# A memory-attention and FP4 feed-forward kernel: the first key weights issued by ScalarE, the first values' weights issued earlier

**Profile.** The page is one execution under the profiler, slowest core; times in us unless marked ns, Lnnn a source line. Parts: engine busy times, 40 slices in busy tenths (PEclk is TensorE's granted clock), DMA queues, the critical chain, the costliest instruction groups (busy, mean ns, idle before and its releaser), DMA issues.

```text
span 281.1 us, 5528 instructions; the slowest of 8 cores (279.0 to 281.1 us)
## 1 busy us (share of the span) xinstructions
PE 269.4 (96%) x2098; PEld 238.7 (85%) x2098; DVE 218.3 (78%) x477; ACT 142.6 (51%) x346; POOL 79.2 (28%) x111
## 2 busy tenths in 40 slices
PE   7899999999899999999999999999999999998993
PEld 7689899999699999888999999989999996775762
DVE  0468996869987785794929989497966889899983
ACT  2687488887846651745262443426344342524430
POOL 4430110110211001052616516272353535320112
PEclk9999999999999999999999999999999999999999
DMA  6869802000000000000000000000000000000002
GB/s 114 215 190 291 282 2 77 0 0 2 0 2 0 2 3 0 2 0 2 0 2 0 2 1 2 2 0 0 2 1 2 1 2 0 2 0 0 3 0 75
DMA packets 8250, 9.04 MB, mean 32 GB/s; under 512 B 1888, under 2 KB 6688, under 8 KB 8224
## 3 DMA queue, kind: packets, MB, share of 16 engines
q1 hardware_dynamic: 8224, 8.69, 11.2%
HBM read 8.17 MB, written 0.52 MB: 31 GB/s over the span
## 4 chain that ended last, share of the span: by engine, by line
PE 70%; DVE 17%; issue 5%; ACT 3%; DMA 2%; POOL 1%; SPq 0%; POOLq 0%; DVEq 0%; ACTq 0%
PE bank L1286 14%; PE bank L1352 8%; PE bank L1319 8%; PE bank L1373 5%; PE bank L1385 5%; PE bank L1302 4%; PE bank L1331 4%; PE bank L1325 4%; PE bank L1422 4%; PE bank L1410 3%; PE bank L1396 3%; DMA W<-L_attn_w_kv 2%; DVE U L1021 2%; PE bank L1439 2%; DVE mom L1005 2%
## 5 line engine op out<-in xcount | busy, mean ns | idle before, releaser
L420 POOL TENSOR_TENSOR W<-U,w 128x512 f32<-128x512 f32 x32 | 41.0, 1280 | 33.7 <-DVE U L1021 33.7
L1021 DVE SCALAR_TENSOR_TENSOR U<-U,gates,mom 128x256 f32<-128x256 f32 x64 | 32.8, 552 | 0.0
L1286 PE MATMUL bank<-wkv_high,cur_high 128*128 128x512 f32 x64 | 28.0, 438 | 1.1 <-DVE wkv_low L799 0.5
L1005 DVE SCALAR_TENSOR_TENSOR mom<-mom,gates,bank 128x256 f32<-128x256 f32 x64 | 27.6, 472 | 0.4 <-PE bank L1422 0.4
L394 POOL CAST cur_high<-yT 128x256 fp32r<-128x256 f32 x10 | 5.4, 542 | 79.2 <-PE bank L1286 55.3
L1286 PE MATMUL bank<-wkv_low,cur_high 128*128 128x512 f32 x64 | 25.3, 395 | 0.0
L1286 PE MATMUL bank<-wkv_high,cur_low 128*128 128x512 f32 x64 | 25.3, 395 | 0.0
L1046 DVE SCALAR_TENSOR_TENSOR dh<-dsl,bank 128x512 f32<-128x512 f32 x12 | 8.2, 687 | 18.3 <-PE bank L1331 18.3
L1439 PE MATMUL bank<-wgu,raw_gate 128*128 128x320 f32 (+1 forms) x64 | 20.7, 464 | 0.6 <-ACT raw_gate L578 0.6
L402 POOL TENSOR_TENSOR vrs<-vss,neghalf 128x4 f32<-128x4 f32 x8 | 8.7, 1086 | 40.9 <-DVE vss L894 40.9
L563 ACT ACTIVATE W<-kk,token_weight 128x128 f32<-128x128 f32 x64 | 20.1, 389 | 0.0
(11 more groups left out here) (193 smaller groups left out, 676.3 us busy)
## 6 DMA issues: line engine op xcount, KB each, us to landing
W<-L_attn_w_kv SPq DMA_DIRECT2D x2, 512.0 KB, 6.8
mom<-L_attn_w_combine SPq DMA_DIRECT2D x1, 1024.0 KB, 12.9
wq<-L_attn_w_q SPq DMA_DIRECT2D x1, 1024.0 KB, 14.2
raw_down<-L_ffn_w_down SPq DMA_DIRECT2D x1, 704.0 KB, 10.8
raw_gate<-L_ffn_w_gate SPq DMA_DIRECT2D x1, 640.0 KB, 6.3
raw_up<-L_ffn_w_up SPq DMA_DIRECT2D x1, 640.0 KB, 8.5
W<-L_attn_w_kv SPq DMA_DIRECT2D x2, 256.0 KB, 6.5
wgu<-window SPq DMA_DIRECT2D x1, 512.0 KB, 5.6
```

The lines of the kernel that those rows point to most:

```text
L420: nc.gpsimd.tensor_tensor(W_v[:, h:h + 2, c, :], u, w01[:, None, :].broadcast_to([P, 2, 2 * DH]), ALU.add).then_inc(pool_W, 1)
L1005: nc.vector.scalar_tensor_tensor(out=mom_v[:, h, :], in0=mom_v[:, h, :], scalar=gates_v[:, h, chunk:chunk + 1], in1=dW_bank[pair][c][:, e ...
L1021: nc.vector.scalar_tensor_tensor(out=u_new, in0=u_old, scalar=gates_v[:, H + h, chunk:chunk + 1], in1=mom_v[:, h, :], op0=ALU.mult, op1=AL ...
L1286: ins = mm(dst[:, :], cur_v[load % 2][x][:, k, :], w[y][:, k, c0:c0 + GW], start=(k == 0 and j == 0), stop=(stop and k == KD - 1 and j == ...
```

**Timings so far.**

| what | value |
|---|---|
| time, median of 3 | 282.84 us (282.79 to 282.89) |
| the profiled execution's own time | 282.87 us |
| its span, slowest core | 281.1 us |
| spans of the 8 cores | 279.0 to 281.1 us |
| TensorE busy | 269.4 us (96%) |
| VectorE busy | 218.3 us (78%) |
| ScalarE busy | 142.6 us (51%) |
| chain that ended last | PE 70%, DVE 17%, issue 5%, ACT 3%, DMA 2% |

**Task.**

```python
ss = _rmsnorm(seq, store_norm_g)
lr = jax.nn.sigmoid(jnp.einsum('bnd,dh->bhn', ss, w_step)) * MAX_LR
mom_gate = jax.nn.sigmoid(jnp.einsum('bnd,dh->bhn', cmean, w_mom))
decay = jax.nn.sigmoid(jnp.einsum('bnd,dh->bhn', cmean, w_decay))
keys, values = jnp.split(ss @ w_kv, 2, axis=-1)
...
def chunk_loss(ws, k, lrc, v):
    pred = _mem_mlp(ws, k)                 # silu(k @ w0) @ w1
    return jnp.sum(jnp.mean((pred - v) ** 2, axis=-1) * lrc)
grads = jax.vmap(jax.grad(chunk_loss), ...)(...)
momentum = _assoc_scan(gm, -grads)
updates = _assoc_scan(gd, momentum)
...                                        # retrieval with mem_w + updates, w_combine
x = _layernorm(x + attention)
x = _layernorm(x + ffn_fp4(x))
```

**Patch.** The two transfers of the first key weights leave SyncE's list and become the first instructions of ScalarE. On SyncE the first group's value weights (512 KB) go up from behind the retrieval gain and the four small gate weights to ahead of these five. All semaphores stay.

```diff
             window_in(0, 0, 1)
             sp.dma_start(sg[:, :], store_g).then_inc(sg_in, 16)
-            sp.dma_start(keys_raw[0][:, 0, :], in_rows[:, 0, 0:GW]).then_inc(k_in[0], 16)
-            for k in range(1, KD):
-                sp.dma_start(keys_raw[0][:, k, :], in_rows[:, k, 0:GW]).then_inc(k_in[k], 16)
             window_in(1, 1, PRE)
             sp.dma_start(w01[:, 0:DH], mem_w0).then_inc(w0_in, 16)
+            values_in(0)
             sp.dma_start(rg[:, :], retrieve_g).then_inc(small_in, 16)
             for j, w in enumerate((w_mom, w_decay, w_step, w_gate)):
                 sp.dma_start(wsm_v[:, :, j, :], w.rearrange("(k p) h -> p k h", p=P)).then_inc(small_in, 16)
-            values_in(0)
             sp.dma_start(w01[:, DH:2 * DH], mem_w1).then_inc(w1_in, 16)
...
         @block.scalar
         def _(act):
+            for k in range(KD):
+                act.dma_start(keys_raw[0][:, k, :], w_kv[k * P:(k + 1) * P, 0:GW]).then_inc(k_in[k], 16)
```

**Predicted.** The chain of waits starts with the first key half's transfer, then TensorE without a gap; the gain is bounded by its 1.19 us idle. 282.84 - 0.9 + 0.15 = 282.09, about 282.1 us, 8 times in 10 between 281.5 and 283.0.

**Effect.** Change in run time: +0.29%.

| | before | after |
|---|---|---|
| time, median of 13 executions each | 282.84 us | 283.87 us (282.96 to 284.30) |
| the profiled execution's own time | 282.87 us | 283.26 us |
| its span, slowest core | 281.1 us (core 3) | 281.5 us (core 7) |
| spans of the 8 cores | 279.0 to 281.1 us | 279.2 to 281.5 us |
| TensorE busy, slowest core | 269.4 us | 269.5 us |

The kernel became slower: ratio 1.0029, 95% interval 1.0020 to 1.0038. The ratio leaves out disturbed executions, one of before's among them, and is taken over the rest, so it need not equal the quotient of the medians.

What follows compares the result with a forecast made beforehand.

Steps and rivals of the forecast that it cites:

- Only the first microseconds count, and their gain or loss reaches the end: First 14 us: the change acts only there; from the first key product TensorE is the chain without a gap.
- The keys are issued 0.9 us sooner and so land 0.9 us sooner, everything else staying in place: Start: keys issued from about 0.72 us on ScalarE, scaled at about 7.25 us, first product at about 8.75 us.
- priced all of it at 0.15 us: Shared transfer engines, 93% busy from 6 to 8 us: keys, both windows and values give back 0.15 us.
- Only one core's wait was read: TensorE between 8 and 10 us: busy 0.81 of 2.00 us, so the gain is bounded by 1.19 us idle.
- ScalarE has time for the issues, and its table load still fits: ScalarE at the start: about 0.85 us of added issuing fits, as it is free until 3.57 us.
- The second window moves up by 0.9 us, or else ScalarE's squares hold the copy of the keys: Second window's squares, at 9.74 us ahead of ScalarE's key copy, must move up about 0.9 us or hold the gain back.
- The small transfers behind the values have over a microsecond to spare: Small transfers feed gain-scaled weights that TensorE reads first at 16.5 us, with over a microsecond to spare.
- The way to slower was put on the second window: Second window delayed a microsecond or more holds up key copy and transposes; near 283.6 us; slower by over 0.2%: chance 0.11.

**Why the prediction was wrong.**

The forecast was 282.1 us, faster, with 281.5 to 283.0 us as range; measured were 283.87 us, slower by 0.29% in the ratio. Point by point:

- **Only the first microseconds count, and their gain or loss reaches the end.** Right. From the first key product to the end the slowest core took 271.3 us before and 271.4 us after.
- **The keys are issued 0.9 us sooner and so land 0.9 us sooner, everything else staying in place.** This is the step that failed, in both halves. The issue did move from 1.62 to 0.73 us, but the first key half took 5.2 us in the mean from issue to landing instead of 4.7, and landed 0.4 us sooner instead of 0.9: 2.2 us sooner on the core that had been the slowest, and 1.8 to 1.9 us later on two others. No core waited for it any more at VectorE's scaling, where five did before, but three still waited for the second half, until 7.6 to 8.9 us. And everything else didn't stay in place. The keys' 512 KB went out on a second queue at the same moment as the first window's 128 KB and ahead of the 1 KB gain, whose places in time had not changed. The window took 4.0 us in the mean to land instead of 2.2, and the gain 5.6 instead of 2.3. The window's squares started at 4.14 to 5.97 us instead of 3.57, and the gain reached VectorE at 8.3 and 8.5 us on two cores instead of by 4.9. What had waited for keys now waited for the window or the gain; the mean first key product moved from 8.46 to 8.99 us, the latest from 9.76 to 10.10. With the keys alone on ScalarE and the values in their old place, the squares were as late (4.19 to 5.95 us) and the gain again; with the values alone moved, both were on time on all cores; with the keys on ScalarE but issued 0.95 us behind the window, both were on time again. So the keys' early issue on the second queue is what makes the window and the gain late, not the values. Whether the values add to the latest core is open: the latest first product was at 9.73 us with the keys alone moved and at 10.19 us with the values alone moved (there it waited for the keys), in one trace each. The prediction did name the keys, both windows and the values as sharing the transfer engines, but priced all of it at 0.15 us, and the gain was not in it. At the metric there was no 0.9 us to take 0.15 off: the latest first key product came 0.34 us later.
- The Trainium skill, "DMA: Bandwidth & Descriptors", section "Queues, rings and completion order", says that each transfer engine alternates between the queues that have work, a packet at a time; its "Rules for kernel authors" say that transfers spread over issuing engines interleave, and that only issue time is saved. The traces agree in kind: 0.9 us of issue time was saved, and two transfers whose issue had not moved took up to 3.2 and 4.9 us longer to land (the window on core 2, 2.0 to 5.2 us; the gain on core 5, 2.2 to 7.1 us). How packets alternated wasn't seen in a trace.
- **Only one core's wait was read.** What could be won was bounded from the core that was slowest before, 1.19 us of idle TensorE between 8 and 10 us. Before the change three of the eight cores had no wait for keys at VectorE's first scaling (5.1 us), and all of them had the window on time. These had next to nothing to win from earlier keys and could lose by a late window or gain: their first product went from 8.18, 7.37 and 7.52 us to 8.12, 9.76 and 9.91. The metric takes the slowest core, and it is another one after: core 3 gained 1.83 us, and cores 2, 5 and 7 lost 2.4, 2.4 and 1.2.
- **ScalarE has time for the issues, and its table load still fits.** Right: the two issues took 0.88 us, the first function ended at 3.14 us, and the squares then waited for the window alone.
- **The second window moves up by 0.9 us, or else ScalarE's squares hold the copy of the keys.** It was not decisive: on the slowest core the squares of the second window started at 9.85 us behind ScalarE's other work, and its copy of the keys waited 0.61 us for TensorE.
- **The small transfers behind the values have over a microsecond to spare.** It held in the profiled execution after (the gate products, the first readers, started right behind TensorE's earlier work, at 14.5 to 16.7 us). It didn't hold with the values alone moved: GpSimd waited up to 2.14 us for the last small weight, TensorE then up to 1.62 us, and the kernel was slower by 1.1% in the ratio (286.63 us against 283.14).
- **The way to slower was put on the second window.** It came by the first window and the gain instead, and by TensorE's clock, which the prediction did not price at all. Where the first window is late, TensorE stands idle between its 22 dummy transposes (over by 6.5 us) and the window's transposes; on the worst core of each of two traces these started at 7.64 and 7.77 us. In half of the executions after (12 of 24, against 3 of 30 before) some core then has a lower mean clock, 0.993 or less, and those executions have a median of 284.35 us against 283.29 for the others. None of them was traced; that the idle time is behind it is shown by filling it: with eight more dummy transposes there, 1 of 11 executions had such a core.

The main cause of the measured outcome: the keys' early transfers on a second queue delay the first window and the gain, by which the latest first key product moved from 9.76 to 10.10 us in the profiled executions; and the idle time of TensorE that this opens costs speed in the work behind it. The second part is the larger one in the median: with eight more dummy transposes in that idle time the same kernel took 283.53 us, beside 284.40 us without them and 283.22 us before the change, so 0.87 us is what the idle time costs in speed, and about 0.31 us, hardly more than the spread, is left for the late inputs. The 13 executions of the comparison divide more evenly: the eight without a core at 0.993 or less have a median of 283.26 us, 0.42 above before, and all 13 one of 283.87. How the loss splits between window and gain, and whether the values add to it, was not separated.

**What to carry to other kernels.**

A transfer that is issued earlier on a second queue can hold up those beside it, as here. Before moving one to another queue, list what else is on its way at that moment and which of it is needed first, on every core and not only on the one that was slowest; here a head start of 0.95 us for the small urgent transfer kept it on time, and issuing both at the same moment cost it 0.6 to 2.4 us. Look at landing times as well as issue times: 0.9 us of earlier issue was worth 0.4 us of earlier landing in the mean. Where filler work keeps TensorE's clock up, its length is tuned to one arrival time: if an input may land later, look whether the filler still reaches it.

**What the runs showed of the hardware.**

- The granted clock in the profile isn't the whole of it. In a second profiled execution of the changed kernel, on its slowest core, the granted clock reads 1.00 from 8 to 12 us, but 12 dummy transposes took 2.77 us, 0.23 us each, as the first 22 of the kernel do (4.96 us), where 12 took 1.47 us on another core, in the first profiled execution, behind a wait that was nearly as long (1.29 and 1.19 us). The duration of a known instruction showed the slow stretch that the column didn't; the mean of the whole execution was 0.997 for that core, and that comes from its last 6 us, where the column reads 0.87. So the count of executions by mean clock above can miss some that were slowed.
- A window transfer of 128 KB issued 0.43 us behind the first of 512 KB on another queue, and behind 1 KB of single numbers on its own, was used at 5.72 to 9.20 us; the spread between cores that run the same program was 3.5 us. Before the change the key scaling on eight cores already spread from 5.10 to 8.13 us.
- SyncE's issue of one transfer, 0.37 to 0.48 us mostly, can take much longer: the 64 KB of memory weights took 3.37 us on core 1 when the gain was issued ahead of the window. Everything behind it on SyncE moved with it. What made it long was not looked into.
